# A recommendation model's attention tiles: the user row turned inside the next tile, and the next tile's first twelve one-hot chunks made in one run

## Chip, cores, metric

One Trainium2 chip, one NeuronCore of it. The metric is device time in microseconds of one execution: the median of three runs for the kernel before.

## The reference

2048 rows, 40 history steps, two embedding tables of 12500 rows and 64 columns each; `D = 128`.

```python
seq_embed  = concat(emb_seq[i][seq_inputs[:, :, i]] for i in range(2))      # rows x 40 x 128
item_embed = concat(emb_seq[i][item_inputs[:, i]] for i in range(2))        # rows x 128
q = broadcast(item_embed)
info = concat([q, seq_embed, q - seq_embed, q * seq_embed])
h = sigmoid(info @ att_W1 + att_b1)                                         # 512 -> 80
h = sigmoid(h @ att_W2 + att_b2)                                            # 80 -> 40
logits = where(seq_inputs[:, :, 0] != 0, h @ att_Wf + att_bf, -2**32 + 1)
user_info = einsum('bl,bld->bd', softmax(logits), seq_embed)
x = batchnorm(concat([user_info, item_embed, dense_inputs, three sparse embeddings]))
x = prelu(x @ ffn_W1 + b1);  x = prelu(x @ ffn_W2 + b2);  return sigmoid(x @ out_W + out_b)
```

## The kernel before

The rows are cut into 16 tiles of 128. Each of the five engines has its own program, written out by hand; they meet at counting semaphores. Each has a loop `Fori(0, PAIRS)` of eight turns whose body holds two tiles (`half` 0 and 1), because many buffers are double.

**History rows.** GpSimd (POOL) gathers most of the 40 history rows of a tile, and the item row, one indirect DMA for each column of indices: 2 for the item and 74 for the history, a tile ahead of use. It starts a tile's gathers when the row numbers are there (`idx_ready`, from `row_numbers` on VectorE) and the tile before last is consumed (`tile_consumed`, from TensorE).

**One-hot rows.** The last three steps are not gathered. Both tables lie in SBUF as bf16 triples (`split`), 49 chunks (`CH`) of them. For each chunk VectorE compares `rel` with the chunk's number (`heat`) into one of 14 slots of `hot`, and TensorE multiplies (`grow`: six matmuls of 384 columns a chunk, into the two PSUM banks `grown`). When all 49 are in, VectorE picks the right half (`pick`), and the rows join the last history group.

**Attention.** The 40 steps are ten groups of four. For a group TensorE transposes the rows (`turn_group`), ScalarE copies them (`copy_group`, to `hist_t`), VectorE multiplies by the item (`product`), TensorE runs `layer1` (two matmul pairs), VectorE adds the item's part (`add_item`), ScalarE takes `sigmoid1`, TensorE `layer2`, ScalarE `sigmoid2`, TensorE `logits_of`. Groups 0 to 6 are the early ones (`EARLY = 7`): their chain is spread by hand over six chunks of `grow` for each group (`PER = 6`). Then come seven more chunks, group 7, 8, 9, the early softmax and weighted sums on VectorE (`add_group`), and at the end the late logits, the merged softmax and the user row.

**The end of a tile.** TensorE waits for `user_ready`, transposes the user row into `grown[1]`, ScalarE scales it into `x`, TensorE multiplies `x` by three chunks of the first feed-forward layer (chunks 1 and 2, item and dense, ahead of the wait for the user's copy), and ScalarE writes `part`. TensorE waits for `part_ready` and starts the next tile: item row and dense row transposed into `mid`, ScalarE's three steps (`x` twice, `item_t`), the item product (`item_part`), history groups 0 and 1, then the first `grow`. VectorE begins the tile with `heat(0, 9)`, then the next tile's row numbers, then the copy `dense_now` for this tile, and only then `product(0, 0)`.

All 16 tiles done, the sparse rows (gathered by POOL behind the history) go through the feed-forward layers in eight pairs.

Of the kernel before, what the change touches and what calls it, by code (L numbers as in the profile page):

```python
# [24 lines left out]
ALU = mybir.AluOpType  # L25
ACT = mybir.ActivationFunctionType
# [7 lines left out]
def build(nc, dense, sparse, seq, item, emb_sparse, emb_seq, att_w1, att_b1, att_w2, att_b2, att_wf, att_bf,  # L34
# [28 lines left out]
    assert FULL == P - 1 and 0 < SHORT < CH and (2 * CH) % HOTS == 0 and EARLY * PER < CH and V % 2 == 0 and MP == G - 1  # L63
# [11 lines left out]
    with ctx:  # L75
# [12 lines left out]
        wrap_sparse = sb("wrap_sparse", [P, TILES, NS])  # L88
# [20 lines left out]
        picked = sb("picked", [P, NB, MC])  # L109
        items = sb("items", [P, 2, D])  # L110
        sparse_rows = sb("sparse_rows", [P, TILES, NS * E])
        dense_rows = sb("dense_rows", [P, TILES, ND])
        dense_now = sb("dense_now", [P, ND])
# [51 lines left out]
        x = sb("x", [P, 3, P])  # L165

        part = sb("part", [H1, ROWS])
# [108 lines left out]
        def _(sp):  # L276
# [4 lines left out]
            with nc.allow_non_contiguous_dma(reason="short index rows and vectors by partition"):  # L281
# [18 lines left out]
                sp.dma_start(dense_rows[:, :, :], dense.rearrange("(t p) n -> p t n", p=P)).then_inc(ffn_weights_loaded, 16)  # L300
# [34 lines left out]
        def _(gp):  # L335
# [5 lines left out]
            with gp.Fori(0, PAIRS) as pair:  # L341
                for half in range(2):
# [3 lines left out]
                    wait(gp, tile_consumed, tile + 1)  # L346
# [25 lines left out]
        def _(pe):  # L372
# [12 lines left out]

            with pe.Fori(0, PAIRS) as pair:
                for half in range(2):
# [121 lines left out]
                    pe.wait_ge(part_ready, tile + 1)  # L509

# [38 lines left out]
        def _(act):  # L549
# [49 lines left out]

            act.wait_ge(lanes_ready, 1)  # L600
# [3 lines left out]
            with act.Fori(0, PAIRS) as pair:  # L604
                for half in range(2):
# [68 lines left out]
                    act.wait_ge(user_turned, tile + 1)  # L674
                    normalised(x[:, 0, :], 0, grown[1][:, 0:P]).then_inc(user_copied, 1)
                    wait(act, part_done, tile + 1)
                    nc.scalar.activation(part[:, bass.ds(tile * P, P)], mid[0:H1, 0:P], ACT.Identity, bias=fb1[:, :])\
                        .then_inc(part_ready, 1)


# [24 lines left out]
        def _(dve):  # L705
# [8 lines left out]
            nc.vector.memset(raw[:, TILES, :], 0)  # L714
            nc.vector.memset(masked_logit[:, :], MASKED)
# [107 lines left out]

            with dve.Fori(0, PAIRS) as pair:
                for half in range(2):
# [20 lines left out]
                    def heat(first, end):  # L846
                        for c in range(first, end):
                            slot = (half * CH + c) % HOTS
                            dve.wait_ge(hot_used, tile * CH + (c + 1))
                            last = nc.vector.tensor_scalar(hot[:, slot, :], rel[half][:, :, 0:RC], float(c), None, ALU.is_equal)  # L850
                            last.then_inc(hot_ready, 1)
                        if end == CH:
                            dve.wait_ge(hot_ready, tile * CH + CH)
                            dve.sem_inc(rel_used, 1)
# [160 lines left out]
```

## Time and profile before

| | |
|---|---|
| median of three runs | 1790.48 us (1789.52 to 1793.23) |
| profiled execution | 1789.06 us, span 1787.2 us |
| mean granted TensorE clock | 0.900 of full speed |
| TensorE matmuls busy | 1453.3 us (81%), 7602 instructions |
| VectorE busy | 886.1 us (50%) |
| ScalarE busy | 474.3 us (27%) |
| POOL busy | 1211.1 us (68%), 1269 instructions |

The span runs from the first to the last instruction of the profiled execution. Busy shares are means over a tile's stages, which have different limits, so the sections are read from the chain of waits and the timeline around a tile's end. 1.00 of granted clock is 2.4 GHz, 0.50 is 1.2 GHz.

### The profile page before, as it was taken

The numbers are of one execution on the slowest core, as the hardware profiler recorded it, in microseconds if no ns is written. First come the engines' busy times: TensorE is split into PE (matmuls) and PEld (weight loads), VectorE is DVE, ScalarE is ACT, GpSimd is POOL, SyncE is SP. The second block draws the span as 40 slices with busy tenths as digits, with TensorE's granted clock in tenths as the row PEclk, the third lists the DMA queues.
The fourth block names the chain that finished last, engine by engine and source line by source line (L and its number), as shares of the span: only waits on it lengthen the run. The fifth ranks groups of instructions, "written<-read, shape, count | busy, mean of one in ns | idle before, by whom it ended". The sixth has DMA issues, their size and how long they took to land.

```text
span 1787.2 us, 23446 instructions
## 1 busy us (share of the span) xinstructions
PE 1453.3 (81%) x7602; PEld 805.7 (45%) x7602; DVE 886.1 (50%) x2217; ACT 474.3 (27%) x813; POOL 1211.1 (68%) x1269
## 2 busy tenths in 40 slices
PE   0098896969789796979969797897969799697978
PEld 0054453535445353545535353554535355453532
DVE  4545545464544545454554645455454545445453
ACT  2323123131322213132231323222231312322133
POOL 6777777777777675776757676676757677577600
PEclk9999897989989898988979798898979999897985
DMA  6411111121111111111211111121111112112200
GB/s 138 106 28 45 27 34 39 28 44 27 45 28 33 34 27 40 27 44 22 45 22 27 40 27 43 24 45 23 27 40 27 42 25 45 21 27 45 25 1 0
DMA packets 58900, 64.25 MB, mean 36 GB/s; under 512 B 33351, under 2 KB 33683, under 8 KB 58263
## 3 DMA queue, kind: packets, MB, share of 16 engines
q0 software_dynamic: 40448, 41.50, 14.2%
q1 hardware_dynamic: 17474, 14.55, 2.9%
q10 hardware_dynamic: 850, 6.50, 1.4%
q8 instruction: 78, 1.28, 0.3%
q14 instruction: 50, 0.41, 0.1%
HBM read 62.36 MB, written 0.11 MB: 35 GB/s over the span
## 4 chain that ended last, share of the span: by engine, by line
PE 77%; DVE 10%; ACT 5%; issue 5%; DMA 1%; SPq 1%; DVEq 1%; ACTq 0%
PE grown L416 44%; PE pre L429 8%; PE pre L431 8%; PE mid L438 5%; PE turned L401 4%; PE mid L445 4%; DVE stage L850 3%; DVE sums L911 2%; ACT stage L622 2%; ACT hist_t L612 1%; DMA stage<-in_L_rec_emb_seq_dram 1%; ACT x L593 1%; SPq L297 1%; PE mid L455 1%; DVE split L783 1%
## 5 line engine op out<-in xcount | busy, mean ns | idle before, releaser
L337 POOL DMA_INDIRECT hist<-in_L_rec_emb_seq_dram,idx x1184 | 1135.2, 959 | 362.1 <-issue 336.2
L416 PE MATMUL grown<-stage,split 128*128 128x384 bf16 x4704 | 838.9, 331 | 0.0
L416 PEld LDWEIGHTS grown<-stage,split 128*128 128x128 bf16 x4704 | 459.5, 99 | 389.1 <-issue 119.9
L850 DVE TENSOR_SCALAR stage<-rel 128x768 bf16<-128x768 bf16 x784 | 377.3, 541 | 19.8 <-issue 19.6
L833 DVE TENSOR_TENSOR prod_t<-turned,item_t 128x512 f32<-128x512 f32 x160 | 110.7, 692 | 410.8 <-ACT hist_t L612 410.8
L617 ACT ACTIVATE hidden<-pre 80x512 f32<-80x512 f32 x160 | 94.6, 591 | 556.5 <-DVE pre L841 556.5
L841 DVE TENSOR_TENSOR pre<-pre,item_part 80x512 f32<-80x512 f32 x160 | 111.0, 694 | 221.4 <-PE pre L431 220.1
L429 PE MATMUL pre<-hist_t,w_hist 128*80 128x512 f32 x320 | 168.7, 609 | 29.9 <-ACT hist_t L612 29.9
L431 PE MATMUL pre<-prod_t,w_raw 128*80 128x512 f32 x320 | 170.5, 615 | 0.0
L911 DVE SCALAR_TENSOR_TENSOR sums<-hist,weight,sums 128x128 f32<-128x128 f32 x576 | 159.3, 349 | 0.6
L612 ACT COPY hist_t<-turned 128x512 f32<-128x512 f32 x160 | 93.5, 584 | 227.9 <-PE turned L401 227.0
L622 ACT ACTIVATE stage<-mid,b 128x256 f32<-128x256 f32 x160 | 75.7, 473 | 276.4 <-PE mid L438 276.4
L445 PEld LDWEIGHTS mid<-wf,stage 128*128 128x128 f32 x640 | 90.0, 193 | 72.0 <-ACT stage L622 65.8
L445 PE MATMUL mid<-wf,stage 128*128 128x2 f32 x640 | 88.5, 243 | 36.7 <-ACT stage L622 36.7
L401 PE MATMUL turned<-ident,hist 128*128 128x128 f32 x592 | 104.5, 309 | 0.0
L438 PE MATMUL mid<-hidden,w 80*64 80x256 f32 x640 | 104.4, 405 | 0.0
L337 POOL DMA_INDIRECT items<-in_L_rec_emb_seq_dram,idx x32 | 30.3, 948 | 103.4 <-DVE idx L732 97.0
L401 PEld LDWEIGHTS turned<-ident,hist 128*128 128x128 f32 x592 | 86.7, 166 | 13.9 <-issue 7.0
L431 PEld LDWEIGHTS pre<-prod_t,w_raw 128*80 128x80 f32 x320 | 49.1, 154 | 91.9 <-issue 74.0
L499 PE MATMUL grown<-ident,stage 128*128 128x128 f32 x16 | 7.1, 445 | 101.5 <-DVE stage L963 101.5
L429 PEld LDWEIGHTS pre<-hist_t,w_hist 128*80 128x80 f32 x320 | 45.9, 151 | 56.6 <-ACT hist_t L612 46.1
L453 PE MATMUL mid<-ident,dense_now 128*8 128x128 f32 x16 | 6.0, 376 | 76.4 <-DVE dense_now L867 76.4
(119 smaller groups left out, 645.6 us busy)
## 6 DMA issues: line engine op xcount, KB each, us to landing
hist<-in_L_rec_emb_seq_dram,idx POOLq DMA_INDIRECT x1184, 2.5
keys<-key_rows SPq DMA_DIRECT2D x34, 384.0 KB, 4.0
stage<-in_L_rec_emb_seq_dram ACTq DMA_DIRECT2D x4, 1372.0 KB
sparse_rows<-in_L_rec_emb_sparse_dram,idx_sparse POOLq DMA_INDIRECT x48, 3.3
stage<-in_L_rec_emb_seq_dram ACTq DMA_DIRECT2D x4, 183.8 KB
raw<-in_r_seq_inputs_dram SPq DMA_DIRECT2D x1, 600.0 KB, 15.8
items<-in_L_rec_emb_seq_dram,idx POOLq DMA_INDIRECT x32, 3.4
w_raw<-in_L_rec_att_W_dram SPq DMA_DIRECT2D x1, 160.0 KB
```

What stands on the lines that cost most here:

```text
L337: gp.indirect_dma_start(rows, None, table, bass.IndirectOffsetOnAxis(ap=index, axis=0)).then_inc(landed, 16)
L401: last = nc.tensor.transpose(turned[g % 2][:, j * P:(j + 1) * P], hist[:, half, step * D:(step + 1) * D], ident[:, :])
L416: last = nc.tensor.matmul(grown[n][:, 0:MC], split[n][:, c, k, :], hot[:, slot, n * MC:(n + 1) * MC], start=(c == 0 and k == 0), stop=(c = ...
L429: nc.tensor.matmul(pre1[g % 2][0:A1, :], w1_hist[:, :], hist_t[:, g % 2, :], start=True, stop=False)
L431: nc.tensor.matmul(pre1[g % 2][0:A1, :], w1_prod, prod_t[:, g % 2, :], start=False, stop=True)\
L438: last = nc.tensor.matmul(pre2[UP * k:UP * (k + 1), :], w2[:, :], hidden1[:, g % 2, k * N // 2:(k + 1) * N // 2], start=True, stop=True)
L445: last = nc.tensor.matmul(logits[:, g * G + 2 * j:g * G + 2 * j + 2], hidden2[:, j * P:(j + 1) * P], wf[:, :], start=True, stop=True)
L612: nc.scalar.copy(hist_t[:, slot, :], turned[slot][:, :]).then_inc(group_copied, 1)
L622: nc.scalar.activation(hidden2[:, :], pre2[:, :], ACT.Sigmoid, bias=b2[:, :])\
L841: nc.vector.tensor_tensor(columns, columns, item_part[:, :].unsqueeze(1).broadcast_to([A1, G, P]), ALU.add).then_inc(item_added, 1)
L850: last = nc.vector.tensor_scalar(hot[:, slot, :], rel[half][:, :, 0:RC], float(c), None, ALU.is_equal)
L911: nc.vector.scalar_tensor_tensor(acc, row, by, acc, ALU.mult, ALU.add).then_inc(sum_step, 1)
```

## The change

The user row's transposition, scaling and feed-forward product leave the end of the tile: a function `finish` runs them inside the next tile, after `layer1(0)` and two more chunks of `grow`; the first tile runs it on zeroed buffers into a spare column block of `part`, and one call stands behind the loop. `x` becomes double and `part` longer by 128 columns. The user row is transposed into `mid[:, 384:512]` instead of `grown[1]`, and all three products now stand behind the wait for its copy. `tile_consumed` moves with it.

A tile's `grow(0, 6)` runs first in the tile, ahead of the item row, and every later `grow` is six chunks further on; behind the early logits one chunk is left of seven. VectorE makes the next tile's first twelve one-hots (`heat(tile + 1, 1 - half, 0, 12)`) in one run after the last `add_item` and ahead of the late logits. The dense row's copy is made one tile ahead, into a double buffer. TensorE's transposition of history group 0 goes ahead of the item product, ScalarE copies `item_t` first of its three steps, and TensorE waits for the first step of the late softmax before it writes `mid`.

```diff
@@ gpsimd
-                    wait(gp, tile_consumed, tile + 1)
+                    wait(gp, tile_consumed, tile + 2)
@@ tensor
+            def finish(done, half):
+                pe.wait_ge(user_ready, done)
+                nc.tensor.transpose(mid[:, 3 * P:4 * P], user[:, :], ident[:, :]).then_inc(user_turned, 1)
+                pe.wait_ge(user_copied, done)
+                pe.sem_inc(tile_consumed, 1)
+                for c in (1, 2, 0):
+                    k = CHUNKS[c][1]
+                    last = nc.tensor.matmul(mid[0:H1, 0:P], fw1[0:k, c, :], x[half][0:k, c, :], start=(c == 1), stop=(c == 0))
+                last.then_inc(part_done, 1)
+
+            pe.wait_ge(piece_ready, 2 * NB)
             with pe.Fori(0, PAIRS) as pair:
...
+                    pe.wait_ge(rows_copied, tile + 1)
+                    grow(0, PER)
                     pe.wait_ge(items_landed[half], 16 * NB * (pair + 1))
+                    pe.wait_ge(dense_ready, tile + 1)
+                    pe.wait_ge(softmax_step, tile * 4 + 1)
                     nc.tensor.transpose(mid[:, 0:P], items[:, half, :], ident[:, :])
-                    pe.wait_ge(dense_ready, tile + 1)
-                    nc.tensor.transpose(mid[0:ND, P:2 * P], dense_now[:, :], ident[:, :]).then_inc(item_turned, 1)
+                    nc.tensor.transpose(mid[0:ND, P:2 * P], dense_now[:, half, :], ident[:, :]).then_inc(item_turned, 1)
+                    turn_group(0)
                     pe.wait_ge(item_copied, tile + 1)
                     nc.tensor.matmul(mid[0:A1, 0:P], w1_item[:, :], item_t[:, :], start=True, stop=True)\
                         .then_inc(item_part_done, 1)
-                    pe.wait_ge(piece_ready, 2 * NB)
-                    pe.wait_ge(rows_copied, tile + 1)
-                    turn_group(0)
                     for g in range(EARLY):
                         if g + 1 < EARLY:
                             turn_group(g + 1)
-                        grow(g * PER, g * PER + 2)
+                        grow(g * PER + 6, g * PER + 8)
                         layer1(g)
-                        grow(g * PER + 2, g * PER + 4)
+                        grow(g * PER + 8, g * PER + 10)
+                        if g == 0:
+                            pe.wait_ge(item_part_ready, tile + 1)
+                            finish(tile + 1, 1 - half)
                         if g >= 2:
                             logits_of(g - 2)
+                        if g == 1:
+                            pe.wait_ge(part_ready, tile + 1)
                         if g >= 1:
                             layer2(g - 1)
-                        grow(g * PER + 4, g * PER + 6)
+                        grow(g * PER + 10, g * PER + 12)
...
                     turn_group(EARLY)
-                    grow(EARLY * PER, EARLY * PER + 3)
+                    grow((EARLY + 1) * PER, CH)
                     layer1(EARLY)
-                    grow(EARLY * PER + 3, CH)
-                    pe.wait_ge(softmax_step, tile * 4 + 1)
+                    pe.wait_ge(softmax_step, tile * 4 + 3)
                     layer2(EARLY)
...
                     logits_of(EARLY + 2).then_inc(logits_done, 1)
-                    pe.wait_ge(item_part_ready, tile + 1)
-                    pe.wait_ge(user_ready, tile + 1)
-                    nc.tensor.transpose(grown[1][:, 0:P], user[:, :], ident[:, :]).then_inc(user_turned, 1)
-                    for c in (1, 2, 0):
-                        if c == 0:
-                            pe.wait_ge(user_copied, tile + 1)
-                            pe.sem_inc(tile_consumed, 1)
-                        k = CHUNKS[c][1]
-                        last = nc.tensor.matmul(mid[0:H1, 0:P], fw1[0:k, c, :], x[0:k, c, :], start=(c == 1),
-                                                stop=(c == 0))
-                    last.then_inc(part_done, 1)
-                    pe.wait_ge(part_ready, tile + 1)
+            finish(TILES + 1, 1)
+            pe.wait_ge(part_ready, TILES + 1)
@@ scalar
+            def finish(done, half):
+                act.wait_ge(user_turned, done)
+                normalised(x[half][:, 0, :], 0, mid[:, 3 * P:4 * P]).then_inc(user_copied, 1)
+                wait(act, part_done, done)
+                return nc.scalar.activation(part[:, bass.ds((done - 1) * P, P)], mid[0:H1, 0:P], ACT.Identity, bias=fb1[:, :])
...
-                    normalised(x[:, 1, :], 1, mid[:, 0:P])
-                    normalised(x[0:ND, 2, :], 2, mid[0:ND, P:2 * P])
-                    nc.scalar.copy(item_t[:, :], mid[:, 0:P]).then_inc(item_copied, 1)
+                    nc.scalar.copy(item_t[:, :], mid[:, 0:P])
+                    normalised(x[half][:, 1, :], 1, mid[:, 0:P])
+                    normalised(x[half][0:ND, 2, :], 2, mid[0:ND, P:2 * P]).then_inc(item_copied, 1)
+                    copy_group(0, 0)
                     act.wait_ge(item_part_done, tile + 1)
...
-                    copy_group(0, 0)
                     copy_group(1, 1)
+                    finish(tile + 1, 1 - half).then_inc(part_ready, 1)
                     sigmoid1(0, 0)
@@ vector
+            dve.wait_ge(rel_ready, 1)
+            heat(0, 0, 0, 12)
+            dve.sem_inc(user_ready, 1)
             with dve.Fori(0, PAIRS) as pair:
...
-                    dve.wait_ge(rel_ready, tile + 1)
-                    heat(0, 9)
                     row_numbers(tile + 1, 1 - half)
-                    nc.vector.tensor_copy(dense_now[:, :], dense_rows[:, tile, :]).then_inc(dense_ready, 1)
+                    nc.vector.tensor_copy(dense_now[:, 1 - half, :], dense_rows[:, tile + 1, :]).then_inc(dense_ready, 1)
                     wait(dve, item_copied, tile + 1)
                     product(0, 0)
                     product(1, 1)
-                    heat(9, 12)
+                    heat(tile, half, 12, 18)
...
                     add_item(EARLY + 2, (EARLY + 2) % 2)
+                    dve.wait_ge(rel_ready, tile + 2)
+                    heat(tile + 1, 1 - half, 0, 12)
                     dve.wait_ge(logits_done, tile + 1)
```

The other `heat` calls move on by six chunks in the same way.

## Rows read from the trace of the kernel before

**Rows 1.** Waits by engine and line: us in total, times, longest us.

```profile
PE grown L499 <- DVE stage L963: 101.5, 16, 6.6
...
POOL items L337 <- DVE idx L732: 97.0, 11, 11.0
...
PE mid L451 <- issue: 31.1, 7, 4.7
```

**Rows 2.** Chain that ended last, tile inside a pair: start us, us, what.

```profile
774.49 0.49 PE turned L401 x4
...
777.91 0.86 PE pre L429 x2
...
779.63 3.90 PE grown L416 x24
783.53 0.61 PE mid L438 x4
...
797.97 0.24 DVE logit L888
...
813.21 1.80 PE grown L416 x8
```

**Rows 3.** The same chain, the tile before, across the turn of the loop.

```profile
670.63 0.49 PE turned L401 x4
...
692.93 0.24 DVE logit L888
...
711.02 2.35 PE grown L416 x12
```

**Rows 4.** Timeline of TensorE at both boundaries; in brackets, idle before and its end.

```profile
699.47 1.92 PE L506 MATMUL mid<-x,fw 128*80 128x128 f32 x6
705.88 0.47 PE L451 MATMUL mid<-ident,items 128*128 128x128 f32 x1 [4.50 <-issue]
707.19 0.38 PE L453 MATMUL mid<-ident,dense_now 128*8 128x128 f32 x1 [0.84 <-DVE dense_now L867]
708.60 0.71 PE L455 MATMUL mid<-item_t,w_item 128*80 128x128 f32 x2 [1.03 <-ACT item_t L628]
...
807.01 0.47 PE L451 MATMUL mid<-ident,items 128*128 128x128 f32 x1 [0.60 <-ACT part L677]
```

**Rows 5.** Stretches: length, busy us of each engine, granted clock, DMA share, GB/s.

```profile
676.00:692.00 16.00, 12.25 (x63) 5.72 (x61) 9.98 (x29) 4.28 (x9) 12.16 (x13) 1.00 0.31 77
694.00:710.00 16.00, 4.41 (x16) 2.88 (x17) 9.60 (x32) 5.15 (x11) 4.37 (x5) 0.52 0.08 13
...
788.00:790.00 2.00, 2.00 (x4) 0.46 (x2) 1.28 (x6) 0.00 (x0) 1.59 (x2) 0.50 0.55 189
```

**Rows 6.** Timeline of VectorE and ScalarE, both tiles' late stages.

```profile
689.37 0.68 DVE L841 TENSOR_TENSOR pre<-pre,item_part 80x512 f32<-80x512 f32 x1
...
701.83 4.23 DVE L850 TENSOR_SCALAR stage<-rel 128x768 bf16<-128x768 bf16 x9 [2.74 <-issue]
...
779.67 0.69 DVE L841 TENSOR_TENSOR pre<-pre,item_part 80x512 f32<-80x512 f32 x1
780.40 0.59 ACT L617 ACTIVATE hidden<-pre 80x512 f32<-80x512 f32 x1 [1.76 <-DVE pre L841]
```

**Rows 7.** Timeline of POOL: start of a tile's gathers.

```profile
810.01 0.94 POOL L337 DMA_INDIRECT items<-in_L_rec_emb_seq_dram,idx  x1 [7.63 <-DVE idx L732]
811.25 0.94 POOL L337 DMA_INDIRECT items<-in_L_rec_emb_seq_dram,idx  x1 [0.30 <-issue]
```

**Rows 8.** Timeline: start of the first tile, last late logits of the last.

```profile
79.83 4.23 DVE L850 TENSOR_SCALAR stage<-rel 128x768 bf16<-128x768 bf16 x9 [0.16 <-ACT rel L597]
...
88.99 2.85 PE L416 MATMUL grown<-stage,split 128*128 128x384 bf16 x12
...
1729.86 0.23 DVE L888 TENSOR_SCALAR logit<-mid,bf 128x12 f32<-128x12 f32 x1 [3.27 <-PE mid L445]
```

**Rows 9.** Chain over the whole span: longest first grows behind a boundary.

```profile
1332.63 3.84 PE grown L416 x12
```

More of the change, by code:

```diff
@@ L62, in build @@
     PER = 6
-    assert FULL == P - 1 and 0 < SHORT < CH and (2 * CH) % HOTS == 0 and EARLY * PER < CH and V % 2 == 0 and MP == G - 1
+    assert FULL == P - 1 and 0 < SHORT < CH and (2 * CH) % HOTS == 0 and (EARLY + 1) * PER < CH and V % 2 == 0 and MP == G - 1
     assert D == P and A2 <= UP and TILES % 2 == 0 and GROUPS % 2 == 0 and EARLY == 7 and GROUPS == 10
@@ L164, in build @@
         early_sum, odd_sum, user = (pool[:, spare + N // 2 + i * D:spare + N // 2 + (i + 1) * D] for i in range(3))
-        x = sb("x", [P, 3, P])
-        part = sb("part", [H1, ROWS])
+        x = [sb(f"x{h}", [P, 3, P]) for h in range(2)]
+        part = sb("part", [H1, P + ROWS])
         x_sparse = pool[:, 0:2 * W].rearrange("p (k w) -> p k w", k=2)
@@ L298, in _ @@
                 sp.dma_start(raw_sparse[:, :, :], sparse_tiles).then_inc(idx_rest_loaded, 16)
-                sp.dma_start(dense_rows[:, :, :], dense.rearrange("(t p) n -> p t n", p=P)).then_inc(ffn_weights_loaded, 16)
+                sp.dma_start(dense_rows[:, 0:TILES, :], dense.rearrange("(t p) n -> p t n", p=P)).then_inc(ffn_weights_loaded, 16)
                 for c, (first, k) in enumerate(CHUNKS):
@@ L673, in _ @@
                     act.preload_act_table(ACT.Sigmoid)
[L674 to L678, printed above, removed]
+            finish(TILES + 1, 1).then_inc(part_ready, 1)
             def copy_sparse(p):
@@ L714, in _ @@
             nc.vector.memset(raw[:, TILES, :], 0)
+            nc.vector.memset(dense_rows[:, TILES, :], 0.0)
+            for h in range(2):
+                nc.vector.memset(x[h][:, :, :], 0.0)
+            dve.sem_inc(softmax_step, 2)
             nc.vector.memset(masked_logit[:, :], MASKED)
@@ L822, in _, with heat @@
             last.then_inc(sparse_idx_ready, 1)
+            nc.vector.tensor_copy(dense_now[:, 0, :], dense_rows[:, 0, :]).then_inc(dense_ready, 1)
+            def heat(tile, half, first, end):
+                for c in range(first, end):
+                    slot = (half * CH + c) % HOTS
+                    dve.wait_ge(hot_used, tile * CH + (c + 1))
+                    last = nc.vector.tensor_scalar(hot[:, slot, :], rel[half][:, :, 0:RC], float(c), None, ALU.is_equal)
+                    last.then_inc(hot_ready, 1)
+                if end == CH:
+                    dve.wait_ge(hot_ready, tile * CH + CH)
+                    dve.sem_inc(rel_used, 1)
+            dve.wait_ge(rel_ready, 1)
+            heat(0, 0, 0, 12)
+            dve.sem_inc(user_ready, 1)
             with dve.Fori(0, PAIRS) as pair:
@@ L842, in add_item @@
                                                 ALU.add).then_inc(item_added, 1)
[L846 to L854, printed above, removed]
                     def pick():
@@ L874, in _ @@
                     product(2, 0)
-                    heat(12, 15)
+                    heat(tile, half, 18, 21)
                     add_item(1, 1)
-                    heat(15, 18)
+                    heat(tile, half, 21, 24)
                     for g in range(2, EARLY - 1):
                         product(g + 1, 1 - g % 2)
-                        heat(PER * g + 6, PER * g + 9)
+                        heat(tile, half, PER * g + 12, PER * g + 15)
                         add_item(g, g % 2)
-                        heat(PER * g + 9, PER * g + 12)
+                        heat(tile, half, PER * g + 15, PER * g + 18)
                     add_item(EARLY - 1, 0)
-                    heat(PER * EARLY, CH)
+                    heat(tile, half, PER * EARLY + 6, CH)
                     def masked_logits(part, step_before):
@@ L915, in _ @@
                     dve.wait_ge(early_logits_done, tile + 1)
-                    masked_logits(early, tile * 4)
+                    masked_logits(early, tile * 4 + 2)
                     nc.vector.tensor_reduce(neg_max_early[:, :], logit[:, early], AX.X, ALU.max, negate=True)\
@@ L938, in _ @@
                     add_item(EARLY + 2, (EARLY + 2) % 2)
+                    dve.wait_ge(rel_ready, tile + 2)
+                    heat(tile + 1, 1 - half, 0, 12)
                     dve.wait_ge(logits_done, tile + 1)
-                    masked_logits(late, tile * 4 + 2)
+                    masked_logits(late, tile * 4 + 4)
                     nc.vector.tensor_reduce(neg_max_late[:, :], logit[:, late], AX.X, ALU.max, negate=True).then_inc(merge_step, 1)
@@ L968, in prelu1 @@
                 dve.wait_ge(ffn1_done, p + 1)
-                nc.vector.tensor_tensor(z1[:, :], pre1[0][0:H1, 0:W], part[:, bass.ds(p * W, W)], ALU.add).then_inc(z1_step, 1)
+                nc.vector.tensor_tensor(z1[:, :], pre1[0][0:H1, 0:W], part[:, bass.ds(p * W + P, W)], ALU.add).then_inc(z1_step, 1)
                 dve.wait_ge(z1_step, 2 * p + 1)
```

8 lines of the change are left out of this document (4 added, 4 removed).

## Prediction

> **What bounds the kernel now.** I read the waits first, then the chain that ended last around two tile boundaries, then the timeline of those boundaries, then the clock by stretches. The waits put two idles on TensorE at every tile's end [rows 1]: 16 times it waits for the user row (101.5 us in all, 6.3 each), and 7 times, once per turn of the loop of tile pairs, it stands 4.4 us before the item row with nothing to wait for that the profile shows. POOL's wait for the row numbers is the same boundary seen from the gathers.
>
> The chain shows what a tile is made of [rows 2, 3]. From the first one-hot matmuls (711.02) to the end of the early logits (774.49) TensorE works without a gap: 63.47 us. From there to the late logits reaching VectorE is a latency chain: 22.30 us in one tile (670.63 to 692.93), 23.48 in the next (774.49 to 797.97). From there to the next tile's first one-hot matmul is the boundary: 18.1 us (692.93 to 711.02) when the loop turns, 15.2 (797.97 to 813.21) inside a pair. The sum is 103.6 a tile, nearly the whole time. TensorE's useful work in a boundary is small: the timeline has the user row's product, item and dense transposes, the item product and two groups of history [rows 4].
>
> The clock adds to it [rows 5]: granted 1.00 (2.4 GHz) in 676 to 692, then 0.52 on average over 694 to 710, in which TensorE is busy 4.41 of 16 us, so the boundary's work and the first grows run at 1.2 GHz. In the second tile followed it also fell to 0.50 in the latency chain, which is why that one is 1.2 us longer.
>
> **The change, part by part.** *Six of the 49 one-hot chunks go to the tile's start.* A chunk is six matmuls; 24 take 3.90 us at full clock [rows 2], so six chunks are 36 x 0.1625 = 5.85 us. They need the one-hots of the next tile, now made by VectorE right behind the last item sum (end 690.05), 0.47 each [rows 6]: the first is there at 690.5, ahead of TensorE's 692.9, and VectorE makes two while TensorE eats one. So TensorE starts at once, and these 5.85 us lie over the softmax that it used to wait for.
>
> *What they leave behind.* After the early logits there were seven chunks, now one. TensorE's new order there: a history transposition 0.49, one chunk 0.98, layer one 2 x 0.86 [rows 2], done 3.2 us after the early logits. Layer two of that group needs the item sum, which stands on VectorE behind the early weights and two groups of sums: it starts at 779.67 and ends 780.36, the sigmoid ends 780.99 [rows 6], 6.5 us after 774.49. Layer two ran at 783.53, 9.04 after. So six moved chunks take only 2.5 us out of this stage and leave a hole of 3.3. The rest of the chain keeps its distances: VectorE's pick no longer waits for the last grow. New length 22.30 - 2.5 = 19.8.
>
> *The boundary that is left.* Item and dense transposes, three ScalarE steps, the item product, two history groups. From the dense transpose (707.19) to the item product (708.60) were 1.41 us, the product took 0.71, the eight transposes behind it 1.71 (to 711.02), these two at half clock [rows 3, 4]. Now four of the transposes lie under ScalarE's steps: 0.2 + 1.41 + 0.36 + 0.43 = 2.4 us at full clock. At 1.2 GHz it would be about 3.5. I take 2.4, since dense matmuls run ahead of it.
>
> *The user row inside the next tile.* Transposition, ScalarE's scaling, three products. Before, the products' row lasted 1.92 us [rows 4], at 1.2 GHz, two of the three products under the wait for ScalarE; with a transpose of 0.21 (an eighth of 1.71) ahead, 2.1 in all. Now all three stand behind the wait, but at 2.4 GHz: six passes of at most 0.16 (1.92 over 6, halved) behind about 1.0 of transposition and scaling. I take 2.0, bounds 1.5 and 2.9. TensorE does not wait for the row itself: late logits on VectorE begin 2.8 us later (12 x 0.47 = 5.64 from 690.05, against 692.93), the row is ready 6.2 us after that (692.93 to 699.09, where the 2.74 of idle begin), 9 us into the new tile, and is wanted at about 14.
>
> *Loop turn.* The 4.4 us of idle include about 0.6 for the bias step; 3.9 is the stall proper [rows 1, 4]. It stays, now behind the late logits, and half a microsecond lies under the last matmuls: 3.4, seven times. The Trainium skill, "Runtime: NRT & Kernel Launch", Instruction fetch mechanics, says that a taken branch to code that is not at hand makes the sequencer fetch it before it goes on; the trace agrees, an idle at each turn of the pair loop and none of the kind inside a pair. By that rule moving the branch cannot remove the stall, and the sum with 3.4 stands; a sum without it would be 24 us lower.
>
> *Row numbers, dense copy, gathers.* The copy is a tile ahead, so off the path. VectorE after the user row: a loop stall of 2.74 every second tile [rows 6], 1.1 for numbers and copy (706.06, where the one-hots end, to the dense transpose at 707.19), then the first product, 0.69 like the item sum. That ends 10.8 us into the tile (13.5 behind a turn); TensorE wants it at 5.85 + 2.4 + 1.95 + 0.86 = 11.1 (14.5). It is covered by 0.3 to 1.0 us only: if VectorE is later, this product is what is late next, one for one. POOL queues 76 gathers a tile, 1.25 us each, after a wait for the row numbers, here 7.63 [rows 7]: 95 us. Their start now waits for the user row's scaling, some 15 us into a tile, so they end 110 us after that tile's start, about 14 us into the next, whose last groups are wanted 70 us in or later. Nothing waits, at a price of zero; with 95 us a tile POOL nears its own limit, and a slip of a microsecond a tile would need over 50 tiles to show.
>
> *Start and end.* One-hots start at 79.83, first grow was 88.99 [rows 8]; now TensorE can begin at 80.4. The tail from the last late logits (1729.86) to the end was 57.3; twelve one-hots for a tile that does not exist delay it 2.8, the user row's products 0.6: 60.7.
>
> **Sum.** At full clock a tile is 5.85 + 2.4 + (63.47 - 0.40 + 2.0) + 19.8 = 93.1; the 0.40 is the slow part of the first twelve grows, 2.35 us against 1.95. Then 80.4 + 16 x 93.1 + 7 x 3.4 + 60.7 = 1654.5 us of span, and 1.9 around it (1789.06 against 1787.2): 1656.4.
>
> The clock is the unknown term. Before, the first twelve grows of a tile took 2.35 us in the one followed and 3.84 in the worst, against 1.95 [rows 3, 9], and one tile of the two lost 1.2 in the latency chain. After: the 3.3 us hole lies ahead of a stage that is half idle, so I count a fall in each tile and sometimes a second, 1.7; at the start 1.4 behind a loop turn and 0.6 without one, 1.0 on average. 2.7 a tile, bounds 0 and 13: 16 x 2.7 = 43. That gives 1699.6. The profiled execution is 1.4 under the median of the runs, so **1701 us**, 5.0% less than 1790.48.
>
> **Rivals.** *The clock holds* (under 1.5 us a tile, 0.13): TensorE goes from the late logits straight into dense work. 1656 to 1682, around 1670. Against it: the new hole, and 3.4 idle at each turn.
>
> *More comes back than I count* (0.22): 4.2 to 8 us a tile, 1725 to 1785, around 1745. For it: VectorE's small slack at the first product (2 us late each tile is 32 us), the loop stall with gathers now running beside it (POOL stood still there before; twice the stall is 27 us), a clock that falls twice in the late stage. Each alone stays under 1740; two are needed.
>
> *Slower* (0.07): the clock stays at 1.2 GHz from the hole through the six grows. In 676 to 692 TensorE was busy 12.25 us [rows 5], about 8.6 of it behind the chunks; at half clock up to 8.6 more, of which half is on the chain, 5.85 for the six chunks, 2 for item and user work: 13 a tile, 1656.4 + 208 + 1.4 = 1866. It decides from 8.3 a tile (1790.5 - 1657.8, over 16). For it: the granted clock did fall in that stage with TensorE busy half of the time. Against it: it came back by itself in the same stage, and after each boundary once TensorE worked without gaps (1.00 behind 711 us, where the grows take 1.95 again). The Trainium skill, "TensorE: Matmul & The Clock Gate", Part 1, has the throttled state as the default that activity lifts; by that, a hole ahead of sparse work is this rival, and the six dense chunks are what ends it. The trace agrees on both sides.
>
> *No change* (0.03): within 0.2%, 3.6 us, about what a measurement here can tell from none; the same 8.3 a tile met by chance.
>
> **How the numbers follow.** The forecast, 1.5 to 4.2 us of clock a tile, has 0.55 and by itself spans 1682 to 1725. From the faster rival I take the upper two thirds, from the next the lower two thirds: 1666 to 1750 holds about 8 in 10. Faster 0.55 + 0.13 + 0.22 = 0.90, same 0.03, slower 0.07.
>
> **What the profile after would show.** The wait of TensorE for the user row gone from the list or under 1 us each; the loop stall still there seven times, now ahead of one-hot matmuls; a gap of about 3 us in TensorE between layer one and layer two of the eighth group; six chunks directly behind the late logits; item transposes to first later grow in 2.4 to 3.5 us; granted clock near 1.00 over the boundary except behind the loop turn; POOL's waits for row numbers replaced by shorter ones or none. The prediction is wrong if a wait of TensorE for VectorE's first product or for the scaled user row exceeds 2 us a tile, if the clock lies at 0.5 for more than 8 us a tile, or if history groups come late.

## The result, and the profile after

The changed kernel takes 1716.03 us (median of four runs, 1711.40 to 1727.88) against 1790.2 us in the same comparison: a ratio of 0.9593, 95% interval 0.954 to 0.9645. The forecast was 1701 us; the measured time is 15 us above it and inside its range of 1666 to 1750. The profiled execution took 1711.4 us, its span is 1709.6 us, and the mean granted clock rose from 0.900 to 0.930.

The waits, engine by engine and line by line: us in total, times, longest.

```profile
PE grown L427 <- DVE stage L839: 76.1, 8, 53.3
PE mid L449 <- ACT hidden L625: 52.5, 16, 3.3
POOL items L337 <- PEq L390: 23.2, 5, 5.3
DVE wrap L735 <- issue: 20.2, 7, 3.0
PE mid L393 <- ACT x L595: 10.9, 17, 0.6
PE mid L388 <- DVE stage L975: 9.0, 1, 9.0
```

The user row, 101.5 us of TensorE's idle before [rows 1], is waited for once, at the very end (L388). In its place stands a new wait for ScalarE's sigmoid before layer two, 3.3 us in each of the 16 tiles (L449). The first row is the start of the kernel (53.3) and seven loop turns of some 3.3 us: it names VectorE, but the one-hots had been there for 6 us (VectorE's run of twelve starts at 666.79 below, TensorE's first chunk at 673.23), so this is the stall that stood at the item row before. POOL waits for TensorE five times, and TensorE never for a history group.

The chain that ended last, a boundary inside a pair, and then the late stage of the tile behind it: start, us, what.

```profile
575.01 5.87 PE grown L427 x36
580.88 0.11 PE mid L466
...
583.02 1.95 PE grown L427 x12
...
588.64 0.12 PE mid L388
...
590.56 1.95 PE grown L427 x12
...
648.02 0.51 PE turned L412 x4
648.55 0.59 ACT hist_t L620
649.15 1.28 ACT L660
650.45 0.42 ACT weight L662 x2
...
653.03 0.70 DVE pre L865
653.75 0.60 ACT hidden L625
...
654.49 0.67 PE mid L449 x4
```

Six chunks take 5.87 us and start as the late logits end, the item row costs 2.14 (580.88 to 583.02) and the user row 1.92 (588.64 to 590.56). Where 15.2 us lay between two tiles' dense work [rows 2], there are 8.0 with the six chunks in them. The late stage shows what the hole waits for: a load of ScalarE's tables (L660, 1.28), the early weights, VectorE's weighted sums, the item sum, the sigmoid. This chain is as long as before; it used to run beside seven chunks, and now runs beside one.

The timeline of the same late stage and of the loop's turn behind it; in brackets the idle before and what ended it.

```profile
649.33 1.02 PE L440 MATMUL pre<-hist_t,w_hist 128*80 128x512 f32 x2
...
654.49 0.65 PE L449 MATMUL mid<-hidden,w 80*64 80x256 f32 x4 [3.28 <-ACT hidden L625]
...
658.23 1.99 PE L440 MATMUL pre<-hist_t,w_hist 128*80 128x512 f32 x2 [0.68 <-ACT hist_t L620]
666.79 5.59 DVE L839 TENSOR_SCALAR stage<-rel 128x768 bf16<-128x768 bf16 x12
...
673.23 7.54 PE L427 MATMUL grown<-stage,split 128*128 128x384 bf16 x36 [3.45 <-DVE stage L839]
...
682.03 0.45 PE L470 MATMUL mid<-item_t,w_item 128*80 128x128 f32 x2 [0.60 <-ACT x L595]
```

And the same stretches: length, busy us of PE, PEld, DVE, ACT and POOL, granted clock, DMA share, GB/s.

```profile
652.00:656.00 4.00, 0.95 (x6) 0.52 (x7) 4.00 (x14) 1.23 (x3) 3.09 (x4) 0.98 0.17 27
656.00:664.00 8.00, 6.64 (x17) 2.61 (x18) 4.40 (x15) 1.75 (x3) 6.16 (x7) 0.58 0.43 128
664.00:670.00 6.00, 4.63 (x23) 2.32 (x23) 5.93 (x15) 2.72 (x5) 4.48 (x5) 0.96 0.15 27
670.00:674.00 4.00, 0.77 (x3) 0.44 (x4) 3.05 (x10) 1.08 (x5) 3.06 (x4) 0.50 0.17 33
674.00:677.00 3.00, 3.00 (x13) 1.46 (x11) 2.70 (x12) 2.42 (x2) 2.11 (x3) 0.61 0.13 25
677.00:684.00 7.00, 6.39 (x44) 4.25 (x42) 3.69 (x14) 2.37 (x6) 5.48 (x6) 1.00 0.16 30
```

TensorE stands in the hole with the clock at 0.98; behind it the clock is at 0.58 over 8 us, and a pair of matmuls that takes 1.02 at full clock takes 1.99. The clock comes back by itself, falls again as the late stage ends (0.50 over 670 to 674, the stretch of the loop's stall), and is full again three us into the six chunks, which take 7.54 us there instead of 5.87. Before, 0.52 lay over 16 us of the boundary followed [rows 5]; now there are two falls, each about half as long. Inside a pair there is only the first in four of the eight pairs. In the first two and the last two pairs a second fall follows there too, and the tile behind it takes 74.6 to 76.0 us from its first chunk to its last early logits, where 73.15 is the best.

Tile by tile, the trace gives 74.6 us on average from the first chunk to the last early logits (73.15 in the best tiles), 21.8 for the late stage, and 3.4 for each loop turn. The middle of the execution repeats in pairs of 96.2 and 98.3 us, 194.5 together, where the trace before has 103.6 a tile on average.

### The profile page after: what moved, and what is told of

Read it like the earlier page. It is cut to its first block, busy times and chain, and to the rows that moved or that the text cites. A ratio compares the mean times of both kernels' runs of the same rounds, so it can differ in the third digit from the quotient of the medians.

```text
span 1709.6 us, 23508 instructions
## 1 busy us (share of the span) xinstructions
PE 1453.4 (85%) x7609; PEld 796.8 (47%) x7609; DVE 884.2 (52%) x2233; ACT 473.2 (28%) x815; POOL 1211.8 (71%) x1269
## 4 chain that ended last, share of the span: by engine, by line
PE 79%; DVE 7%; ACT 7%; issue 3%; DMA 1%; SPq 1%; DVEq 0%; ACTq 0%
PE grown L427 46%; PE pre L440 8%; PE pre L442 8%; PE mid L449 5%; PE mid L456 4%; PE turned L412 4%; DVE stage L839 2%; ACT hist_t L620 2%; DVE sums L922 2%; ACT stage L630 1%; ACT x L595 1%; PE mid L393 1%; ACT L660 1%; DMA stage<-in_L_rec_emb_seq_dram 1%; DVE pre L865 1%
## 5 line engine op out<-in xcount | busy, mean ns | idle before, releaser
L427 PE MATMUL grown<-stage,split 128*128 128x384 bf16 x4704 | 846.5, 333 | 76.1 <-DVE stage L839 76.1
L839 DVE TENSOR_SCALAR stage<-rel 128x768 bf16<-128x768 bf16 x796 | 382.7, 540 | 0.0
L440 PE MATMUL pre<-hist_t,w_hist 128*80 128x512 f32 x320 | 180.0, 646 | 23.8 <-ACT hist_t L620 23.8
L442 PE MATMUL pre<-prod_t,w_raw 128*80 128x512 f32 x320 | 177.3, 637 | 0.0
L449 PE MATMUL mid<-hidden,w 80*64 80x256 f32 x640 | 104.6, 404 | 52.5 <-ACT hidden L625 52.5
L456 PEld LDWEIGHTS mid<-wf,stage 128*128 128x128 f32 x640 | 94.8, 203 | 72.1 <-ACT stage L630 65.9
L456 PE MATMUL mid<-wf,stage 128*128 128x2 f32 x640 | 93.2, 250 | 36.6 <-ACT stage L630 36.6
L412 PE MATMUL turned<-ident,hist 128*128 128x128 f32 x592 | 100.4, 292 | 0.0
L412 PEld LDWEIGHTS turned<-ident,hist 128*128 128x128 f32 x592 | 80.4, 158 | 16.9 <-issue 9.6
L449 PEld LDWEIGHTS mid<-hidden,w 80*64 80x64 f32 x640 | 32.1, 134 | 75.4 <-issue 73.7
L899 DVE TENSOR_SCALAR logit<-mid,bf 128x28 f32<-128x28 f32 (+1 forms) x32 | 7.4, 232 | 94.2 <-PE mid L456 94.2
```

Source lines behind the costliest of these rows:

```text
L412: last = nc.tensor.transpose(turned[g % 2][:, j * P:(j + 1) * P], hist[:, half, step * D:(step + 1) * D], ident[:, :])
L427: last = nc.tensor.matmul(grown[n][:, 0:MC], split[n][:, c, k, :], hot[:, slot, n * MC:(n + 1) * MC], start=(c == 0 and k == 0), stop=(c = ...
L440: nc.tensor.matmul(pre1[g % 2][0:A1, :], w1_hist[:, :], hist_t[:, g % 2, :], start=True, stop=False)
L442: nc.tensor.matmul(pre1[g % 2][0:A1, :], w1_prod, prod_t[:, g % 2, :], start=False, stop=True)\
L449: last = nc.tensor.matmul(pre2[UP * k:UP * (k + 1), :], w2[:, :], hidden1[:, g % 2, k * N // 2:(k + 1) * N // 2], start=True, stop=True)
L456: last = nc.tensor.matmul(logits[:, g * G + 2 * j:g * G + 2 * j + 2], hidden2[:, j * P:(j + 1) * P], wf[:, :], start=True, stop=True)
```

## The experiments

Each kernel is the changed one with the edit shown, and was timed against the kernel before; three dots mark what is left out of an edit, and where chunks move, the `grow` and `heat` calls in between move with them. "In front" are the chunks that a tile multiplies ahead of its item row, "made ahead" the one-hots that VectorE makes ahead of the late logits.

**No chunk in front.** The seven chunks return behind the early logits; user row and dense copy stay as changed.

```
- grow(0, PER)                       # ahead of the item row
...
- grow((EARLY + 1) * PER, CH)
- layer1(EARLY)
+ grow(EARLY * PER, EARLY * PER + 3)
+ layer1(EARLY)
+ grow(EARLY * PER + 3, CH)
...
- heat(tile + 1, 1 - half, 0, 12)
+ heat(tile + 1, 1 - half, 0, 6)
```

> All of the change stands, but no chunk is grown ahead of the item row: seven chunks lie behind the early logits again, and VectorE makes six one-hots ahead of the late logits. Theory (the moved user row and the dense copy carry the gain; six chunks in front buy nothing by themselves): a tile loses 5.9 us of chunks in front, gets back 2.5 in the late stage and about 3 as a wait of TensorE for VectorE's first product, so it stays within 1 us a tile of the changed kernel, 1700 to 1735 us. Rival (the six chunks in front are what covers the softmax): their 5.85 us come back as idle on top, 3 to 5.9 us a tile, 1765 to 1810.

Measured 1667.79 us, ratio 0.9308 (0.9293 to 0.9324). It is 48 us faster than the changed kernel. The rival, that the six chunks are needed as cover, falls; the theory was right that they buy nothing by themselves, but it took them as even within 1 us a tile, and they are a loss. The boundary inside a pair in its timeline:

```profile
559.56 1.28 ACT L678 ACT_TABLE_LOAD   x1
559.60 0.61 PE L456 MATMUL mid<-wf,stage 128*128 128x2 f32 x4 [0.57 <-ACT stage L631]
...
560.53 0.33 PE L466 MATMUL mid<-ident,items 128*128 128x128 f32 x1 [0.33 <-DVE logit L900]
...
561.80 1.28 ACT L683 ACT_TABLE_LOAD   x1
563.09 0.27 ACT L635 COPY item_t<-mid 128x128 f32<-128x128 f32 x1
...
564.10 0.72 PE L470 MATMUL mid<-item_t,w_item 128*80 128x128 f32 x2 [2.69 <-ACT x L596]
...
565.46 3.97 PE L427 MATMUL grown<-stage,split 128*128 128x384 bf16 x12
```

With nothing in front, TensorE hardly waits for the softmax (0.33 us) and not for VectorE's product. It waits 2.69 us for ScalarE's item steps, which stand there behind the late exponentials and the two table loads around them (the second ends at 563.08, and only then the item's copy begins). From the late logits (end 560.21) to the first chunk are 5.25 us; the changed kernel spends 8.0 there. Of those 8.0 the item row is 2.14, so 5.87 us of chunks cover 3.1 us of boundary (5.25 - 2.14). The first chunks here run at half clock (3.97 us for twelve matmuls instead of 1.95), and still a pair takes 191.1 us against 194.5. A loop turn adds 1.3 us to the gap instead of 3.4, because its stall lies over the wait for ScalarE. That six one-hots are made ahead here and not twelve is hardly the reason for the 48 us: a run below with six chunks in front and eight made ahead shows no difference.

**Three chunks in front, nine made ahead.** Four chunks stay behind the early logits.

```
- grow(0, PER)
+ grow(0, 3)
...
- grow((EARLY + 1) * PER, CH)
- layer1(EARLY)
+ grow(EARLY * PER + 3, EARLY * PER + 6)
+ layer1(EARLY)
+ grow(EARLY * PER + 6, CH)
...
- heat(tile + 1, 1 - half, 0, 12)
+ heat(tile + 1, 1 - half, 0, 9)
```

> Three chunks in front instead of six, nine one-hots made ahead instead of twelve, four chunks behind the early logits. Theory (the gap of 3.3 us behind layer one of the eighth group is a loss that chunks could fill): three chunks move from where they cost 2.9 us into the gap, and about 1.4 us come back as a wait for the first product: 1.5 us a tile less, 1675 to 1700 us, gap under 0.6 us. Rival (what stands in front is all needed as cover): slower than the changed kernel by 1 to 3 us a tile, 1732 to 1765.

Measured 1641.81 us, 0.9176 (0.9159 to 0.9193), better than I expected. Its timeline, at the hole and at the boundary:

```profile
726.02 0.65 PE L449 MATMUL mid<-hidden,w 80*64 80x256 f32 x4 [0.53 <-ACT hidden L626]
...
739.16 3.09 PE L427 MATMUL grown<-stage,split 128*128 128x384 bf16 x18
...
744.63 0.45 PE L470 MATMUL mid<-item_t,w_item 128*80 128x128 f32 x2 [1.73 <-ACT x L596]
```

The hole is 0.53 us instead of 3.28, the late stage takes 19.93 us in 15 of 16 tiles, at full clock in the one followed, and the boundary costs 3.1 of chunks and 1.73 of waiting. The two tiles of a pair take about 92.6 and 95.0. Of the 6.9 us a pair that it gains, about 3.7 are the late stages and the rest the boundaries.

**The hole filled with useless work.** 18 matmuls of 384 columns between layer one and layer two of the eighth group. They write a bank that is free there, and nothing reads their product.

```
  layer1(EARLY)
+ for _ in range(18):
+     nc.tensor.matmul(turned[0][:, 0:MC], split[0][:, 0, 0, :],
+                      split[0][:, 0, :, :].rearrange("p k e -> p (k e)"), start=True, stop=True)
```

> The changed kernel with work added: 18 matmuls of 384 columns whose product nobody reads (both operands from the split tables, into the idle PSUM bank of history group 8) stand in TensorE's gap of 3.3 us behind layer one of the eighth group. Theory (the gap lets the clock fall, and the late stage then runs at 1.2 GHz for about 4 us): with the gap filled the stage keeps 2.4 GHz and shrinks from 21.7 to 19.9 us, about 30 us in all, 1680 to 1695 us, though TensorE does more. Rival (the clock of the late stage has another reason, half-idle work by itself): no gain, 1712 to 1725.

Measured 1677.46 us, 0.9359 (0.9344 to 0.9375). More work makes the kernel 38.6 us faster. The stretches of a late stage (from 734.25 to 754.00), columns as above:

```profile
734.00:742.00 8.00, 7.08 (x40) 3.70 (x39) 6.13 (x20) 4.63 (x7) 6.16 (x7) 1.00 0.17 28
742.00:754.00 12.00, 8.53 (x41) 4.03 (x42) 10.17 (x30) 4.09 (x8) 8.95 (x11) 1.00 0.33 92
```

The clock holds at 1.00 and the stage takes 19.75 us in ten of the tiles: the length at full clock that the prediction worked out (19.8). In the other six the clock still falls, about halfway through the stage, which then takes 20.4 to 20.8. So the idle itself does not lengthen the stage, which is as long as the chain of the sigmoid makes it; what lengthens it is the clock behind the idle. That the idle holds no useful chunk costs more on top: the kernel with four chunks there takes 1641.8. The Trainium skill, "TensorE: Matmul & The Clock Gate", section HAM oscillation, describes a kernel whose idle between bursts drops the clock in each turn of its loop; here 0.58 behind an idle of 3.28 us and 1.00 with the idle filled say the same of a wait for another engine.

**One part undone.** First the dense row's copy, back in its tile behind the row numbers; then the user row, back at the tile's end. All else is as changed.

```
- nc.vector.tensor_copy(dense_now[:, 1 - half, :], dense_rows[:, tile + 1, :]).then_inc(dense_ready, 1)
+ nc.vector.tensor_copy(dense_now[:, half, :], dense_rows[:, tile, :]).then_inc(dense_ready, 1)
```

> One part undone: the dense row is copied in its own tile, behind the row numbers, as before. Theory: TensorE then waits for the copy, which is ready about 10 us into a tile against the 5.9 at which TensorE wants it: 3.6 to 4.2 us a tile more, with some clock lost, 1775 to 1795 us. Rival (the copy was not what the item transposes waited for, the user row was): under 1 us a tile, 1716 to 1730.

```
  if g == 0:                         # inside the tile
      pe.wait_ge(item_part_ready, tile + 1)
-     finish(tile + 1, 1 - half)
...
- if g == 1:
-     pe.wait_ge(part_ready, tile + 1)
...
  logits_of(EARLY + 2).then_inc(logits_done, 1)
+ finish(tile + 2, half)
+ pe.wait_ge(part_ready, tile + 2)
```

> One part undone: the user row's transposition and products go back to the end of their tile (behind the late logits), everything else stands. Theory: TensorE waits 9 us for the user row again, the six chunks come after it and cover nothing: about 10 us a tile more, 1870 to 1900 us, slower than the kernel before by about 90. Rival (the chunks in front and the early dense copy carry the gain): 1716 to 1790.

Measured 1776.67 us (0.9918, 0.9902 to 0.9935), inside what I expected, and 1907.53 us (1.0656, 1.0634 to 1.0677; two runs), somewhat above it. The waits of TensorE that come back, in the first kernel:

```profile
PE mid L466 <- DVE dense_now L877: 44.1, 15, 4.9
```

and in the second:

```profile
PE mid L388 <- DVE stage L973: 138.0, 16, 9.1
PE grown L429 <- issue: 31.1, 7, 4.6
```

The copy alone is worth 61 us: in its tile it stands behind twelve one-hots and the late softmax, and TensorE comes to it up to 4.9 us too early. The waits are 44 of the 61 us; the mean granted clock is also lower, 0.909 against 0.930. The user row is worth 191 us, more than the whole gain. Without its move the rest of the change is 117 us slower than the kernel before: VectorE comes to the row later, with twelve one-hots made first, so that each wait is up to 9.1 us where the longest was 6.6 [rows 1], and the six chunks stand behind that wait and cover nothing of it. The loop's stall and the hole of 3.3 are there as well. Two small parts of the change, the history group transposed ahead of the item product and the order of ScalarE's three steps, were not undone by themselves; what they are worth is open.

**Fewer one-hots made ahead.** Six chunks in front, eight made ahead instead of twelve.

```
- heat(tile + 1, 1 - half, 0, 12)
+ heat(tile + 1, 1 - half, 0, 8)
```

> Six chunks in front as in the changed kernel, but only eight one-hots made ahead of the late logits instead of twelve, so the late softmax begins 1.9 us earlier. Theory (the late softmax is covered by the six chunks): no change beyond 6 us, 1710 to 1722 us. Rival (the one-hots' run holds up the user row and with it the tile): 1.9 us a tile less, 1680 to 1690.

Measured 1713.99 us (0.9545, 0.9502 to 0.9588; runs from 1700.82 to 1723.16): no difference within the spread of these kernels. The rival's 1680 to 1690 falls: with six chunks in front the delay that the twelve mean for the late softmax is covered. With three in front I tried seven in place of nine:

```
- heat(tile + 1, 1 - half, 0, 9)
+ heat(tile + 1, 1 - half, 0, 7)
```

> Three chunks in front and only seven one-hots ahead of the late logits (nine in the run with three chunks before, 1642 us). Theory: with three chunks in front the late softmax is no longer covered: ScalarE's item steps stand behind its exponentials, and TensorE waited up to 1.7 us for them; 0.9 us earlier on VectorE is up to 0.9 us a tile inside a pair, half of that over all: 1628 to 1637 us. Rival (TensorE runs out of one-hots instead, as VectorE makes the eighth only behind its first products): 1642 to 1655.

Measured 1641.43 us (0.9166, 0.915 to 0.9181), the same as with nine and not the gain I expected. ScalarE's item steps do come earlier (TensorE waits for them 11.1 us in all instead of 17.3), and the second tile of each pair reaches its early logits 1.0 us sooner, but the late stage of that tile then takes 20.7 us instead of 19.93, 3.4 us of it at 1.2 GHz, and with a longer gap at the turn the gain is gone. Why the clock falls there I can't say.

**Longer loops.** First TensorE's loop alone, four tiles a turn with six chunks in front; then with three in front and seven made ahead, four and eight tiles a turn.

```
- with pe.Fori(0, PAIRS) as pair:
-     for half in range(2):
-         tile = pair * 2 + half
+ with pe.Fori(0, PAIRS // 4) as quad:           # PAIRS // 2 and range(4) for four tiles
+     for quarter in range(8):
+         half, pair, tile = quarter % 2, quad * 4 + quarter // 2, quad * 8 + quarter
```

> The changed kernel with TensorE's loop of four tiles a turn instead of two; nothing else. Theory (each turn stalls TensorE 3.3 us and starts the next tile at 1.2 GHz): 3 turns with the stall instead of 7, each worth 3.3 us and some 1.5 of clock, 15 to 22 us less, 1694 to 1702 us. Rival (the time at the turn is a wait for VectorE, whose loop is left at two tiles and stalls 2.8 us there): the idle stays, 1712 to 1720.

> Three chunks in front, seven one-hots ahead (1641 us before), and TensorE's loop of four tiles a turn. Theory (the two gains lie in different places and add): four turns less, each worth a stall of 3.5 us and 1 to 2 us of slower first grows, 12 to 19 us less, 1622 to 1630 us. Rival (with the tile at 93 us a tile POOL's 76 gathers of 1.25 us each, 95 us, become the limit): 1638 to 1645.

> The same with eight tiles a turn, so TensorE stalls at one turn instead of seven. Theory: two more turns less than with four tiles, 6 to 10 us, 1613 to 1624 us. Rival (POOL's gathers hold the tile at 95 us): no gain over the run with four tiles.

Measured 1704.44 us (0.9518, 0.95 to 0.9537), 1638.71 us (0.9151, 0.9136 to 0.9167) and 1633.72 us (0.9135, 0.9113 to 0.9158). All three are short of what I expected. The first is 12 us below the median of the changed kernel, the runs of which reach down to 1702.8; the second's 2.7 us lies within the runs of the two kernels compared. From seven turns to one, six stalls of about 3.4 us are 20 us, and 7.7 came out (1641.43 to 1633.72). The waits of the last one say why:

```profile
DVE wrap L738 <- issue: 20.1, 7, 3.1
PE pre L444 <- DVE prod_t L860: 9.5, 10, 2.1
PE grown L429 <- issue: 3.2, 1, 3.2
```

TensorE has one stall left, but VectorE still turns its loop seven times, at 2.9 us each, and now TensorE waits for VectorE's first product, up to 2.1 us: 9.5 us in all, where the kernel with seven turns has 2.2. That is 7 of the 12 us that are missing. TensorE's own stall had hidden VectorE's. The first of the three, with six chunks in front, shows the same, four times, behind the four turns at which VectorE stalls and TensorE does not:

```profile
PE pre L444 <- DVE prod_t L859: 4.7, 4, 1.4
```

So I lengthened both:

```
+ with dve.Fori(0, PAIRS // 4) as eight:
+     for eighth in range(8):
+         half, tile = eighth % 2, eight * 8 + eighth
```

> The run with TensorE's loop of eight tiles (1634 us), with VectorE's loop also of eight tiles a turn. Theory (TensorE's stall at a turn had hidden VectorE's own of 2.9 us, which now shows as a wait of 2 us for the first product in the tiles behind VectorE's turns): six turns of VectorE less, about 2 us each, 8 to 14 us less, 1620 to 1627 us, and TensorE's wait for the first product nearly gone. Rival (what is left is the clock's, or POOL's gathers at 95 us a tile): 1630 to 1636 us.

Measured 1624.87 us (1624.03 to 1626.85), 0.9082 (0.9067 to 0.9098): the best version here, 165 us under the kernel before and 91 under the changed one. Its waits:

```profile
PE grown L429 <- issue: 3.3, 1, 3.3
DVE wrap L738 <- issue: 2.9, 1, 2.9
PE turned L414 <- POOLq L361: 2.7, 4, 0.8
PE pre L444 <- DVE prod_t L861: 0.9, 3, 0.5
```

Its next limit shows at the end. POOL starts a tile's gathers without any wait, and two starts in a row lie 95.0 us apart (1354.50 and 1449.50), while most of TensorE's tiles take 91 to 93 us. So TensorE catches up with POOL, and in the last tile it waits four times for gathered rows, 2.7 us in all, which no run above does:

```profile
1354.50 0.94 POOL L337 DMA_INDIRECT items<-in_L_rec_emb_seq_dram,idx  x1 [0.30 <-issue]
...
1449.50 0.94 POOL L337 DMA_INDIRECT items<-in_L_rec_emb_seq_dram,idx  x1 [0.30 <-issue]
```

**The changed kernel once more**, in a second set of runs, to see its spread.

> The changed kernel once more, unaltered, for the spread of its runs and the start of its first tile. Theory (the spread of 1711 to 1728 us comes from where the clock falls and rises, not from the work): again 1705 to 1730 us, with the tiles' dense part between 73.2 and 76.1 us and the late stage at 21.6 to 22.1 us. Rival (an odd start of the run): the spread falls to a few us.

Measured 1718.09 us (1702.8 to 1726.4; 0.9609, 0.9581 to 0.9637): a spread of 24 us again, where the kernel before spreads by 4. The profiled execution of this one (1702.8 us) has pairs of 96.2 and 98.3 us nearly throughout; the first one also had tiles of 97.5 and 100.8, with the late stages equal within 0.5 us and the difference between a tile's first chunk and its early logits, up to 76.1 where the best took 73.15. So the spread lies in that stretch, where the clock comes back behind a fall; what decides in a run how soon it does stays open.

## Why the prediction was right, and where it was off

**Direction and mechanism.** The boundary's idle went, by the steps told, and the parts undone show that the user row and the dense copy carry it. User row inside the tile: 1.92 measured, 2.0 taken. Boundary left: 2.14 against 2.4. Six chunks: 5.87 against 5.85. Hole: 3.28 against 3.3. Loop turn: 3.4 against 3.4, ahead of one-hot matmuls. Tail: 60.8 against 60.7, with the late softmax delayed by 2.6 for 2.8. Gathers: no wait for history, as said. A tile at full clock came out at 73.15 to the last early logits, where the prediction's terms give 73.3, and 19.75 for the late stage, seen with the hole filled, against 19.8.

**What was mis-sized: the clock term.** The prediction counted 2.7 us a tile, 1.7 in the late stage and 1.0 at the start. Measured are 21.77 - 19.8 = 2.0 and 74.6 - 73.15 = 1.5, 3.5 together: 12 us more over 16 tiles. The start of the first tile was 84.73 instead of 80.4, 4.3 more; over the twelve profiles with chunks in front it lay between 81.2 and 87.5, and the prediction took it under all of them. The delay comes from the setup: VectorE's split of the tables ends at 81.40 us, in the profile before at 77.01. The full-clock tile was 0.15 to 0.3 cheaper than taken, some 4 us back. That is the 12 us by which the profiled span, 1709.6, missed the 1697.5 of the sum. The other 3 of the 15 us are the median, 4.6 above the profiled execution and not 1.4, in a kernel that spreads by some 20.

**A sign of being wrong was met.** The prediction called itself wrong if the clock lay at 0.5 for more than 8 us a tile. Over the sixteen tiles, columns as above:

```profile
84.70:1649.00 1564.30, 1408.43 (x7504) 782.56 (x7504) 822.69 (x2081) 427.51 (x764) 1148.53 (x1218) 0.94 0.18 34
```

A mean of 0.94 between levels of 1.00 and 0.50 is some 11 us a tile at 0.5: about 7 in the late stage of every tile, the rest at the start of tiles and in the loop's stall. So the prediction was wrong on how long the clock would lie low, and nearer on what that costs. Were TensorE at work throughout, 11 us at half clock would cost 5.5, above the 4.2 that the forecast allows; measured are 3.5, since TensorE also idles in that time, in the loop's stall and between the steps of the late stage (busy 6.64 of the 8 us behind the hole). That the sign was met and the time still lies in the range is in part luck.

**A sum that does not come out.** The prediction gives 103.6 us for a tile before; the terms it lists add up to 103.0 on average, and 103.6 is the trace's mean from first chunk to first chunk. The forecast is built from the terms and not from this sum.

**What was right in sum and wrong in its reason.** The prediction said that the six chunks lie over the softmax that TensorE used to wait for. But that wait went with the user row. What the chunks cover is the 2.69 us for ScalarE's item steps and little more, which the kernel with none in front shows. In exchange they left the hole. The terms 5.85, 2.5 and 3.3 were all there in the working; set against each other, 5.85 paid for 2.5 and a wait of under 3, they say that six is too many. I summed the change as a whole and did not ask what each part was worth. The parts undone give it: user row 191 us, dense copy 61, six chunks in front minus 48, each with the others in place.

**The rivals.** *Slower*: the clock did fall in every tile, right behind the hole, as that rival had it, but came back within the late stage, 2.0 us a tile and not 13. *The clock holds*: not here. With three chunks in front it holds through the late stage in 15 of 16 tiles, though not at the loop turns, and that kernel ended below this rival's 1656 to 1682, at 1641.8. *More comes back*: VectorE's product was not late (the longest wait for it in the list is one of 0.6 us), though only because TensorE's own loop stall covered VectorE's; with that stall gone behind four of VectorE's turns, it was late by up to 1.4, and with three chunks in front by up to 2.1.

## What to carry to other kernels

Price each part of a change by itself: a move that fills one gap opens another where the work was taken from, and the number of chunks to move has to be weighed at both ends: of the three counts run here, three was better than none and than six. An idle on TensorE can cost more than its length where the clock falls behind it (here 3.4 us of the loop's stall and 1.5 in the tile behind), so a hole that nothing useful fits into can be worth filling with useless matmuls. When a stall is removed from one engine, look for the stall of another engine that it hid, and remove both.

## What the hardware showed that I had not expected

- Useless matmuls in a 3.28 us hole made the kernel 38.6 us faster, with the granted clock of the late stage followed at 1.00, where it was 0.58 behind the hole; the late stage held full clock in ten of the sixteen tiles.
- A loop's turn costs TensorE about 3.4 us and VectorE about 2.9 (20.1 over 7), and the two overlap; removing six of TensorE's seven gave 7.7 us, and six of VectorE's besides another 8.9. The Trainium skill, "Runtime: NRT & Kernel Launch", Instruction fetch mechanics, has a taken branch as a stall for code that must be fetched; the runs agree that the stall goes with the turns, and give it this size.
- Runs of one kernel differed by 24 us, with mean granted clocks of 0.935 (1702.8 us) and 0.921 (1726.4 us).
